# Transposed weights, 16-bit routing and a new order of matmul passes in a routed gate/up/down kernel

## Chip, cores and metric

One NeuronCore of one Trainium2 chip. The metric is the device time of one execution in microseconds; the median of three runs counts. A program's span is the time from its first to its last instruction in the trace.

## What is computed

There are 2048 tokens x of 512 numbers. Each token belongs to one of four experts by its token id. The expert's one 512x512 matrix (ctx) serves as Wg, Wu and Wd alike, so that z = h C^T is gate and up at once:

```python
h = layernorm(x)                              # no gain, no bias
e = min(clip(token_id, 0, 24999) // 6250, 3)
z = h @ ctx[e].T
y = (silu(z) * z) @ ctx[e].T
x = x + y
h2 = layernorm(x)
w = where(weight >= 0, 1, -1) * mean(abs(weight), over each output row)
out = x + h2 @ w.T + bias
```

All of it is float32.

## The kernel before, in words

**Routing (the head).** Token ids lie as 128 partitions x 16 chunks. VectorE compares them with the expert bounds (L462), TensorE sums with triangular masks (L678 to L683), and VectorE gets from the ranks a slot for every token in the order sorted by expert (L476). lane_i and tile_i (L479, L480) split it into row and tile; both are cast to float (L483, L484). tile_hot (L491) and lane_hot (one instruction a chunk of 128 elements: eight on VectorE, L494, three on POOL, L296, five on ScalarE by Abs and Relu, L409, L412) are one-hots, tile_val (L497) puts in the token's number, and sixteen matmuls (L801) make of them ps_slot, from which token_of (L510), the list of tokens in sorted order, is read. L500 to L507, ahead of token_of on VectorE, count the items of each expert. L513 to L541 then make the table of items: item_tile, item_expert and minus_in.

**Tiles and items.** The sorted tokens are 16 tiles of 128 rows, fetched by POOL's indirect DMAs (L247). An item is a pair of tile and expert; there are 19 (16 tiles and 3 possible borders). Item i takes its expert's weights by a run-time address (`bass.ds(expert * ...)`, L717).

**Weights in high and low parts.** Matmuls run in fp32r. Every operand A stands as A_hi + A_lo, and a product is hi*hi + hi*lo + lo*hi: three passes for each of four blocks of 128, twelve matmuls of 512 columns (`product`, L713). The weights come in as they lie in memory (nat, L214), TensorE transposes them by blocks (`prep`, L690: sixteen 32-bit transposes an expert), ScalarE copies ct_hi from PSUM (L343), VectorE subtracts for ct_lo (L548). Experts 0 and 1 are prepared in the head, 2 in item 0 and 3 in item 1 (PREPS). The signs of weight are made in natural layout in 16 bits (L618, item 2), transposed (item 3) and copied to half_sign by ScalarE (L385).

**One item.** ScalarE makes h (norm1, L349); TensorE transposes it to ps_hT; hT_hi (ScalarE), hT_lo (VectorE, `rest`, L561); product1 to ps_z; silu (L356); gate gives gu (L592); transpose_g; gT_hi (L360), gT_lo; product2 of the item before to ps_y; residual (L569). A tile whose items are all done gets statistics (`stats2`), h2 (L370), transpose2, h2T_hi, h2T_lo and product3 to ps_m (eight matmuls with half_sign, fixed addresses), five items (LAG) behind. Each engine's order is written out in its `body(i)`. TensorE's is product1(i), transpose1(i+1), transpose2(i-5), prep or signs, product2(i-1), transpose_g(i), product3(i-5); in items 5 and 6 (`late`) transpose2 is set in the middle of product2, after two of its four blocks.

**Around the head.** VectorE runs, behind the item table: ct_lo of expert 0 block 0, statistics of tile 0, ct_lo blocks 1 to 3, statistics 1, hT_lo, ct_lo of expert 1, statistics 2 (L631 to L638), then its body(0). TensorE runs a block of prep ahead of the slot matmuls, the rest behind them, then `warm(8)`, transpose1(0), `warm(7)` (L796 to L809); warm's matmuls write a bank that nobody reads. They wait for one ct_hi and two ct_lo (L698, L699), and product1 waits for hT_lo (L725). SP's queue loads token ids, experts 0 and 1; experts 2 and 3 once row tiles 0 and 1 are there; weight; bias (L209 to L215). POOL's order is three gathers, constants of item 0, a gather, constants 1, two gathers (L298 to L306), then its body.

Of the kernel before, what the change touches and what calls it, by code (L numbers as in the profile page):

```python
# [20 lines left out]
P = 128  # L21
LOG_P = 7
# [12 lines left out]
POOL_CHUNKS, ACT_CHUNKS = 3, 5  # L35
DVE_CHUNKS = NC - POOL_CHUNKS - ACT_CHUNKS
# [4 lines left out]
def xattn_ffn(nc, x, token_ids, ctx_w, weight, bias, out):  # L41
    f32, f32r, f16, i32 = mybir.dt.float32, mybir.dt.float32r, mybir.dt.float16, mybir.dt.int32
# [3 lines left out]
    with ctx:  # L46
# [7 lines left out]
        def bank(name):  # L54
# [4 lines left out]
        ps_prep = [bank("ps_prep0"), bank("ps_prep1")]  # L59
# [14 lines left out]
        ident, ident16 = sb("ident", [P, P]), sb("ident16", [P, P], f16)  # L74
# [78 lines left out]
        s_nat = [sem(f"s_nat{w}") for w in range(E + 1)]  # L153
        s_ident, s_filled, s_masks, s_iotas = sem("s_ident"), sem("s_filled"), sem("s_masks"), sem("s_iotas")
        s_prep_ps, s_prep_hi, s_prep_lo = sem("s_prep_ps"), sem("s_prep_hi"), sem("s_prep_lo")
        s_row_abs, s_alpha_dram, s_alpha = sem("s_row_abs"), sem("s_alpha_dram"), sem("s_alpha")
        s_sign16, s_sign_ps, s_sign = sem("s_sign16"), sem("s_sign_ps"), sem("s_sign")
        s_lane_off, s_lane_hot, s_table = sem("s_lane_off"), sem("s_lane_hot"), sem("s_table")
# [7 lines left out]
            "ones", "reached0", "reached_end", "reached1", "reached2", "reached3", "onehot", "chunk_sum",  # L166
            "rank", "first_i", "slot", "last_i", "lane_i", "tile_i", "first", "lane", "tile", "first_tile",
            "end_tile", "tile_hot", "lane_hot", "tile_val", "touched", "items_of", "from0", "from1", "from2", "from3",
# [4 lines left out]
        WEIGHT = E  # L173
# [7 lines left out]
        sign_banks = [*ps_prep, ps_m, ps_h2T]  # L181
        prep_banks = [*ps_prep, ps_z, ps_gT, ps_y, ps_m, ps_h2T, ps_prep[0]] + 2 * [*ps_prep, ps_m, ps_h2T]

        def prep_out(n, bank):

            return max((m + 1 for m in range(n) if prep_banks[m] is bank), default=0)
# [21 lines left out]
        def _(sp):  # L208
            sp.dma_start(tid[:], token_ids.rearrange("(p c) -> p c", p=P)).then_inc(s_tid, 16)  # L209
            for w in (0, 1, 2, 3, WEIGHT):  # L210
                if w in (2, 3):
                    sp.wait_ge(s_rows[w - 2], 16)
                src = weight if w == WEIGHT else ctx_w[w]
                sp.dma_start(nat[:, w], src.rearrange("(b p) d -> p b d", p=P)).then_inc(s_nat[w], 16)  # L214
# [9 lines left out]
        def _(pool):  # L224
            g = nc.gpsimd
            g.memset(before[:], 1.0).then_inc(s_filled, 1)
# [10 lines left out]
                            pattern=[[NC, E + 1]], channel_multiplier=-1).then_inc(s_masks, 1)  # L237
            g.affine_select(out=ident[:], in_=ident[:], compare_op=ALU.not_equal, fill=1.0, base=0,
                            pattern=[[-1, P]], channel_multiplier=1).then_inc(s_ident, 1)
            for table, pattern, by_lane in ((iota_lane, [[1, P]], 0), (iota_item, [[1, NIP]], 0),  # L240
                                            (token_no, [[1, NC]], NC), (lane_no, [[1, 1]], 1)):
                g.iota(table[:], pattern=pattern, base=0, channel_multiplier=by_lane,
                       allow_small_or_imprecise_dtypes=True).then_inc(s_iotas, 1)
# [91 lines left out]
        def _(act):  # L335
            a = nc.scalar

            def prep_hi(w, blocks=range(KD)):
                for k in blocks:
                    n = prep_no[w, k]  # L340
                    act.wait_ge(s_prep_ps, n + 1)
                    at = (w * KD + k) * D
                    a.activation(ct_hi[:, at:at + D], prep_banks[n][:], ACT.Copy).then_inc(s_prep_hi, 1)  # L343

            def norm1(j):
                tile = load(act, item_tile, j, NT - 1)
# [25 lines left out]
            def body(i):  # L372
# [48 lines left out]
            for i in range(LAST_ITEM):  # L421
                body(i)
# [428 lines left out]
```

## Time and profile before

| | |
|---|---|
| median of 3 runs | 193.89 us (193.79 to 194.16) |
| the profiled execution: its time | 193.76 us |
| its span | 192.0 us |
| TensorE busy (matmul) | 175.7 us, 923 matmuls |
| VectorE, POOL, ScalarE busy | 123.1, 104.5, 82.4 us |
| DMA | 14.37 MB, 75 GB/s in the mean |

Busy times of engines overlap. A busy TensorE counts matmuls from issue to modelled end, so their starts tell more than their durations. Idle time of an engine matters where the chain passes through it.

### The profile page before, as it was taken

To read this page: it belongs to the slowest core of one execution; us is meant where nothing else is said; L and a number is where in the kernel's file an instruction comes from. 1 tells how busy PE (TensorE), PEld (TensorE's weight loads), DVE (VectorE), ACT (ScalarE), POOL (GpSimd) and SP (SyncE) were. 2 spreads that over 40 slices of the span, in tenths; PEclk is the share of its full clock that TensorE was granted. 3 is DMA by queue.
4 is the path that set the end of the run, shared out by engine and by line. 5 is a ranking of instruction groups with operands and counts; after the bars stand their busy time and mean duration, and the time that the engine had idled before them with its cause. 6 is when DMAs were issued, how large, how long until landed. Compare 5 with 4: busy or idle time off the path is not lost.

```text
span 192.0 us, 3314 instructions
## 1 busy us (share of the span) xinstructions
PE 175.7 (92%) x923; PEld 145.1 (76%) x923; DVE 123.1 (64%) x257; ACT 82.4 (43%) x144; POOL 104.5 (54%) x168
## 2 busy tenths in 40 slices
PE   1589999999999999999999999999999999999740
PEld 0577988888888888888888888888888888888430
DVE  3987889565567485574848475655749474556860
ACT  3683576475445344252444434242534443141300
POOL 3668587622061937557383938466573837172630
PEclk9999999999999999999999999999999999999997
DMA  4759995520020010110101010110101010001021
GB/s 138 301 134 324 398 361 164 161 54 0 9 49 0 2 55 6 52 55 0 58 0 55 2 58 2 55 55 3 55 0 55 0 58 24 31 3 56 24 85 55
DMA packets 6176, 14.37 MB, mean 75 GB/s; under 512 B 1296, under 2 KB 1296, under 8 KB 6160
## 3 DMA queue, kind: packets, MB, share of 16 engines
q0 software_dynamic: 2560, 8.39, 12.6%
q1 hardware_dynamic: 3600, 5.78, 8.8%
q8 instruction: 9, 0.15, 0.3%
q14 instruction: 7, 0.06, 0.1%
HBM read 9.97 MB, written 4.20 MB: 74 GB/s over the span
## 4 chain that ended last, share of the span: by engine, by line
PE 87%; DVE 5%; DMA 3%; issue 1%; POOL 0%; ACT 0%; DVEq 0%
PE ps_z L719 9%; PE ps_z L720 9%; PE ps_z L721 9%; PE ps_y L719 9%; PE ps_y L720 9%; PE ps_y L721 9%; PE ps_m L750 7%; PE ps_m L751 7%; PE ps_gT L687 4%; PE ps_hT L687 4%; PE ps_h2T L687 4%; PE ps_prep L701 2%; DMA xs<-in_x,token_of 2%; PE ps_prep L687 1%; DMA tid<-in_token_ids 1%
## 5 line engine op out<-in xcount | busy, mean ns | idle before, releaser
L255 POOL TENSOR_SCALAR var<-mv 128x1 f32<-128x1 f32 x35 | 7.9, 225 | 60.2 <-DVE mv L576 51.8
L592 DVE SCALAR_TENSOR_TENSOR gu<-ps_z,rs_in,silu 128x512 f32<-128x512 f32 x19 | 14.3, 751 | 35.3 <-ACT silu L356 35.3
L356 ACT ACTIVATE silu<-ps_z,rs_in 128x512 f32<-128x512 f32 x19 | 13.1, 687 | 40.9 <-PE ps_z L721 40.0
L719 PE MATMUL ps_z<-ct_hi,hT_hi 128*128 x76 | 30.6, 403 | 0.0
L719 PE MATMUL ps_y<-ct_hi,gT_hi 128*128 x72 | 30.2, 419 | 0.0
L720 PE MATMUL ps_z<-ct_lo,hT_hi 128*128 x76 | 30.2, 397 | 0.0
L721 PE MATMUL ps_z<-ct_hi,hT_lo 128*128 x76 | 29.9, 393 | 0.0
L721 PE MATMUL ps_y<-ct_hi,gT_lo 128*128 x72 | 28.5, 395 | 0.0
L720 PE MATMUL ps_y<-ct_lo,gT_hi 128*128 x72 | 28.5, 395 | 0.0
L750 PE MATMUL ps_m<-half_sign,h2T_hi 128*128 128x512 f32 x60 | 24.9, 414 | 1.4 <-DVE h2T_lo L561 1.4
L751 PE MATMUL ps_m<-half_sign,h2T_lo 128*128 128x512 f32 x60 | 23.7, 395 | 0.0
L360 ACT ACTIVATE gT_hi<-ps_gT 128x512 fp32r<-128x512 f32 x18 | 10.8, 600 | 26.8 <-PE ps_gT L687 26.8
L257 POOL TENSOR_TENSOR rs<-var,minus_half 128x1 f32<-128x1 f32 x35 | 19.9, 568 | 2.9
L247 POOL DMA_INDIRECT xs<-in_x,token_of x16 | 16.3, 1017 | 5.1 <-issue 3.9
L275 POOL TENSOR_TENSOR xs<-xs,bias_bc 128x512 f32<-128x512 f32 x14 | 18.0, 1286 | 1.9 <-ACT h L370 1.9
L370 ACT ACTIVATE h<-xs,mv 128x512 f32<-128x512 f32 x16 | 11.6, 724 | 16.2 <-DVE mv L576 16.2
L569 DVE TENSOR_TENSOR xs<-ps_y,xs 128x512 f32 x18 | 12.4, 692 | 9.1 <-PE ps_y L721 9.0
L284 POOL TENSOR_TENSOR out_rows<-xs,scaled 128x512 f32<-128x512 f32 x14 | 18.0, 1286 | 0.0
L289 POOL DMA_INDIRECT out_rows_dram<-out_rows,token_of x14 | 15.7, 1121 | 4.0 <-POOL out_rows L284 4.0
L719 PEld LDWEIGHTS ps_z<-ct_hi,hT_hi 128*128 128x128 f32 x76 | 14.3, 188 | 3.6 <-issue 0.3
L721 PEld LDWEIGHTS ps_z<-ct_hi,hT_lo 128*128 128x128 f32 x76 | 14.3, 188 | 3.4
L720 PEld LDWEIGHTS ps_z<-ct_lo,hT_hi 128*128 128x128 f32 x76 | 14.3, 188 | 3.1
(161 smaller groups left out, 338.7 us busy)
## 6 DMA issues: line engine op xcount, KB each, us to landing
nat<-in_ctx_w SPq DMA_DIRECT2D x4, 1024.0 KB, 7.1
nat<-in_weight SPq DMA_DIRECT2D x1, 1024.0 KB, 12.8
xs<-in_x,token_of POOLq DMA_INDIRECT x16, 3.9
bias_bc<-in_bias SPq DMA_DIRECT2D x1, 256.0 KB, 12.4
alpha<-alpha_dram SPq DMA_DIRECT2D x1, 256.0 KB, 3.4
out_rows_dram<-out_rows,token_of POOLq DMA_INDIRECT x14, 2.9
tid<-in_token_ids SPq DMA_DIRECT2D x1, 8.0 KB, 1.6
alpha_dram<-row_abs SPq DMA_DIRECT2D x1, 2.0 KB, 10.9
```

The source lines that it names most:

```text
L247: pool.indirect_dma_start(out=xs[:, j * D:(j + 1) * D], out_offset=None, in_=x, in_offset=bass.IndirectOffsetOnAxis(ap=token_of[:, j:j + 1 ...
L257: g.tensor_tensor(rs[:, j:j + 1], var[:, j:j + 1], minus_half[:], ALU.pow).then_inc(s_rs, 1)
L275: g.tensor_tensor(tile_of(xs, j), tile_of(xs, j), bias_bc[:], ALU.add).then_inc(s_xb, 1)
L284: g.tensor_tensor(out_rows[half][:], tile_of(xs, j), scaled[:], ALU.add).then_inc(s_out, 1)
L289: pool.indirect_dma_start(out=out, out_offset=bass.IndirectOffsetOnAxis(ap=places, axis=0), in_=rows[:], in_offset=None).then_inc(s_scatte ...
L592: v.scalar_tensor_tensor(gu[:], ps_z[:], rs1_in[:, i:i + 1], silu[:], ALU.mult, ALU.mult)\
L687: last = t.transpose(ps[:, b * P:(b + 1) * P], src(b), identity[:])
L719: t.matmul(ps[:], hi[:, blk], c_hi, start=(k == 0), stop=False)
L720: t.matmul(ps[:], hi[:, blk], c_lo, start=False, stop=False)
L721: last = t.matmul(ps[:], lo[:, blk], c_hi, start=False, stop=(k == KD - 1))
L750: t.matmul(ps[:, cols], hi[:, blk], sign, start=(k == 0), stop=False)
L751: last = t.matmul(ps[:, cols], lo[:, blk], sign, start=False, stop=(k == KD - 1))
```

## The change

- The host passes ctx and weight transposed too (`ctx_t`, `weight_t`). raw holds ctx_t; ScalarE's and VectorE's prep read it directly. TensorE's prep and its sign transposes, and ScalarE's half_sign copies, are gone. VectorE makes half_sign in item 3 from weight_t, whose load is new; weight itself is still loaded, for its row means.
- Routing in 16 bits: lane and base (the slot without its lane bits) come from one bit operation each, without casts. tile_hot and tile_val are laid out tile by chunk; lane_hot is two tensors of 128 lanes x 8 chunks, each made by one VectorE instruction from iota_lane, which ScalarE spreads from a row that POOL makes first. POOL and ScalarE no longer make lane_hot. first_i, last_i, first, first_tile and end_tile move behind lane_hot.
- TensorE's fillers: three at the start, four after the rank matmuls, twenty after the slot matmuls, three after transpose1(0), of 16-bit zeros and 512 columns.
- Passes: all hi*hi, then all hi*lo, then all lo*hi. product1 and product2 wait for the high part at their start and for the low part only ahead of the last four. In items 5 and 6 transpose2 stands ahead of the last four.
- ScalarE's order in the head: prep of expert 0, half of expert 1, norm1(0) (without the wait for item_tile), hT_hi, norm1(1), the other half. VectorE waits for item_tile before its first ct_lo.

```diff
-    pool.wait_ge(s_iotas, 4)
-    pool.wait_ge(s_route, R["lane"])
-    for c in range(DVE_CHUNKS, DVE_CHUNKS + POOL_CHUNKS):
-        last = g.tensor_scalar(lane_hot[:, c], iota_lane[:], lane[:, c:c + 1], None, ALU.is_equal)
-    last.then_inc(s_lane_hot, 1)
...
     def prep_hi(w, blocks=range(KD)):
+        act.wait_ge(s_raw[w], 16)
         for k in blocks:
-            n = prep_no[w, k]
-            act.wait_ge(s_prep_ps, n + 1)
             at = (w * KD + k) * D
-            a.activation(ct_hi[:, at:at + D], prep_banks[n][:], ACT.Copy).then_inc(s_prep_hi, 1)
+            a.activation(ct_hi[:, at:at + D], raw[:, w, k], ACT.Copy).then_inc(s_prep_hi, 1)
...
+    a.activation(iota_lane[:], iota_row[:].unsqueeze(2).broadcast_to([P, P, HALF]), ACT.Copy)\
+     .then_inc(s_lane_iota, 1)
     prep_hi(0)
-    prep_hi(1)
-    act.wait_ge(s_item_tile, 1)
+    prep_hi(1, FIRST_HALF)
     norm1(0)
     act.wait_ge(s_hT_ps, 1)
     a.activation(hT_hi[:], ps_hT[:], ACT.Copy).then_inc(s_hT_hi, 1)
+    act.wait_ge(s_item_tile, 1)
     norm1(1)
+    prep_hi(1, SECOND_HALF)
...
+    step("lane", v.tensor_scalar(lane[:], slot[:], P - 1, None, ALU.bitwise_and))
+    step("base", v.tensor_scalar(base[:], slot[:], T - P, None, ALU.bitwise_and))
+    dve.wait_ge(s_iotas, 5)
+    dve.wait_ge(s_lane_iota, 1)
+    after("base")
+    step("tile_hot", v.tensor_tensor(tile_hot[:], iota_base[:], by_tile(base[:]), ALU.is_equal))
+    step("lane_hot0", v.tensor_tensor(lane_hot[0][:], iota_lane[:],
+                                      lane[:, 0:HALF].unsqueeze(1).broadcast_to([P, P, HALF]), ALU.is_equal))
+    after("tile_hot")
+    step("tile_val", v.tensor_tensor(tile_val[:], tile_hot[:], by_tile(token_no[:]), ALU.mult))
+    step("lane_hot1", v.tensor_tensor(lane_hot[1][:], iota_lane[:],
+                                      lane[:, HALF:NC].unsqueeze(1).broadcast_to([P, P, HALF]), ALU.is_equal))
...
+    if i == SIGNS:
+        dve.wait_ge(s_wt_raw, 16)
+        for k in range(KD):
+            v.tensor_scalar(half_sign[:, k], wt_raw[:, k], 0.0, -0.5, ALU.is_lt, ALU.add).then_inc(s_sign, 1)
...
     def product1(i, expert):
-        at_least(pe, s_hT_lo, i + 1)
+        pe.wait_ge(s_hT_hi, i + 1)
         at_least(pe, s_gu, i)
         if i < E:
+            pe.wait_ge(s_prep_hi, prep_no[i, KD - 1] + 1)
+        by_hi(ps_z, hT_hi, ct_hi, expert, start=True)
+        if i < E:
             pe.wait_ge(s_prep_lo, prep_no[i, KD - 1] + 1)
-        product(ps_z, hT_hi, hT_lo, expert).then_inc(s_z, 1)
+        by_hi(ps_z, hT_hi, ct_lo, expert)
+        pe.wait_ge(s_hT_lo, i + 1)
+        by_lo(ps_z, hT_lo, expert).then_inc(s_z, 1)
...
+    def product2(j, expert, between=None):
+        pe.wait_ge(s_gT_hi, j + 1)
         at_least(pe, s_x1, j)
+        by_hi(ps_y, gT_hi, ct_hi, expert, start=True)
+        by_hi(ps_y, gT_hi, ct_lo, expert)
+        if between is not None:
+            transpose2(between)
+        pe.wait_ge(s_gT_lo, j + 1)
+        by_lo(ps_y, gT_lo, expert).then_inc(s_y, 1)
...
+    pe.wait_ge(s_route, R["warm"])
+    warm(3)
...
+    warm(4)
+    pe.wait_ge(s_route, R["tile_val"])
+    for c in range(NC):
+        if c == HALF:
+            pe.wait_ge(s_route, R["lane_hot1"])
+        last = t.matmul(ps_slot, lane_hot[c // HALF][:, :, c % HALF], tile_val[:, :, c],
+                        start=(c == 0), stop=(c == NC - 1))
+    last.then_inc(s_slot_ps, 1)
     pe.wait_ge(s_ident, 1)
-    prep(0, range(1))
-    prep(0, range(1, KD))
-    prep(1)
-    warm(8)
+    warm(20)
+    pe.wait_ge(s_token_of, 1)
     transpose1(0)
-    warm(7)
+    warm(3)
```

`by_hi` and `by_lo` are four matmuls each, one a block k, with the moving operand at `expert * (KD * D) + k * D`; `warm(n)` is n matmuls of warm_src with itself into ps_warm.

## Rows read from the trace of the kernel before

**Rows 1.** The chain that ended last: by engine (page part 4), by line (the chain's query).

```profile
PE 87%; DVE 5%; DMA 3%; issue 1%; POOL 0%; ACT 0%; DVEq 0%
...
by line: PE ps_z L719 9.3%; PE ps_z L720 9.3%; PE ps_z L721 9.2%; PE ps_y L719 8.8%; PE ps_y L720 8.8%; PE ps_y L721 8.7%; PE ps_m L750 7.4%; PE ps_m L751 7.3%; PE ps_gT L687 4.3%; PE ps_hT L687 4.3%; PE ps_h2T L687 4.2%; PE ps_prep L701 1.
```

**Rows 2.** Timeline of the head, all engines: start, duration, engine, line, operation, tiles, [idle before].

```profile
4.61 0.17 DVE L480 TENSOR_SCALAR tile_i<-slot 128x16 int32<-128x16 int32 x1
...
5.17 0.43 DVE L491 TENSOR_TENSOR tile_hot<-tile,iota_item 128x256 f32<-128x256 f32 x1
...
7.31 0.26 DVE L500 TENSOR_TENSOR touched<-end_tile,first_tile 128x4 f32<-128x4 int32 x1
...
7.94 0.57 PE L801 MATMUL ps_hT<-tile_val,lane_hot 128*128 128x16 f16 x16 [0.16 <-DVE item_from L504]
...
8.55 0.17 DVE L510 CAST token_of<-ps_hT 128x16 int32<-128x16 f32 x1
```

**Rows 3.** Timeline, the first tile from its statistics to product 0.

```profile
12.61 0.69 DVE L555 BATCH_NORM_STATS2 bn<-xs 128x6 f32<-128x512 f32 x1 [0.67 <-DMA xs<-in_x,token_of]
...
13.43 0.66 DVE L548 TENSOR_TENSOR ct_lo<-ps_prep,ct_hi 128x512 fp32r<-128x512 f32 x1
...
14.20 0.73 ACT L349 ACTIVATE h<-xs,mv 128x512 f32 x1
...
14.24 2.10 PE L701 MATMUL ps_prep<-ct_hi 128*128 128x512 f32 x8 [0.95 <-DVE ct_lo L548]
...
16.17 0.60 PE L687 MATMUL ps_hT<-ident,h 128*128 128x128 f32 x4
...
16.81 0.60 ACT L419 ACTIVATE hT_hi<-ps_hT 128x512 fp32r<-128x512 f32 x1 [1.88 <-PE ps_hT L687]
...
17.43 0.69 DVE L561 TENSOR_TENSOR hT_lo<-ps_hT,hT_hi 128x512 fp32r<-128x512 f32 x1 [1.33 <-ACT hT_hi L419]
...
18.27 0.49 PE L719 MATMUL ps_z<-ct_hi,hT_hi 128*128 x1
...
20.43 0.68 DVE L555 BATCH_NORM_STATS2 bn<-xs 128x6 f32 x1
```

**Rows 4.** Timeline, gate and g transposes of item 0.

```profile
22.18 0.75 DVE L592 SCALAR_TENSOR_TENSOR gu<-ps_z,rs_in,silu 128x512 f32<-128x512 f32 x1 [0.84 <-ACT silu L356]
...
23.36 0.60 PE L687 MATMUL ps_gT<-ident,gu 128*128 128x128 f32 x4
```

**Rows 5.** Groups by line and form, VectorE: shapes, count | busy us, mean ns | idle before.

```profile
L618 DVE TENSOR_SCALAR sign<-nat 128x512 f16<-128x512 f32 x4 | 1.4, 416 | 0.0
```

**Rows 6.** Tile nat: weight transposes; count, ns min/median/max, first and last start.

```profile
L687 PE MATMUL ps_prep<-ident,nat x28: 272/273/454, 6.7 to 27.8; 128*128 128x128 f32 x28
```

**Rows 7.** Timeline of TensorE in item 3, the sign transposes and what follows.

```profile
41.71 0.61 PE L687 MATMUL ps_prep<-ident,sign 128*128 128x128 f16 x8
...
42.58 0.48 PE L719 MATMUL ps_y<-ct_hi,gT_hi 128*128 x1
```

**Rows 8.** DMA issues (page part 6): count, KB each, median us to landing.

```profile
nat<-in_ctx_w SPq DMA_DIRECT2D x4, 1024.0 KB, 7.1
nat<-in_weight SPq DMA_DIRECT2D x1, 1024.0 KB, 12.8
```

**Rows 9.** Timeline, transpose2 and its low part in item 5.

```profile
56.99 0.60 PE L687 MATMUL ps_h2T<-ident,h 128*128 128x128 f32 x4
...
58.26 0.69 DVE L561 TENSOR_TENSOR h2T_lo<-ps_h2T,h2T_hi 128x512 fp32r<-128x512 f32 x1 [0.77 <-ACT h2T_hi L365]
...
59.17 0.48 PE L750 MATMUL ps_m<-half_sign,h2T_hi 128*128 128x512 f32 x1
```

**Rows 10.** VectorE's two bias additions: count, ns min/median/max, first and last start.

```profile
L599 DVE TENSOR_TENSOR xs<-xs,bias_bc x2: 682/867/1052, 179.6 to 180.5; 128x512 f32<-128x512 f32 x2
```

**Rows 11.** Tile ps_y between 10 and 14, the same columns.

```profile
L687 PE MATMUL ps_y<-ident,nat x4: 384/421/421, 11.0 to 11.6; 128*128 128x128 f32 x4
```

**Rows 12.** Windows near the end: busy us per engine, granted clock after POOL, DMA.

```profile
187.00:189.00 2.00, 0.00 (x0) 0.00 (x0) 0.00 (x0) 0.00 (x0) 0.00 (x0) 1.00 0.34 131
```

More of the change, by code:

```diff
@@ L165, in xattn_ffn @@
         R = {name: n + 1 for n, name in enumerate((
[L166 to L168 removed]
+            "warm", "ones", "reached0", "reached_end", "reached1", "reached2", "reached3", "onehot", "chunk_sum",
+            "rank", "slot", "lane", "base", "tile_hot", "lane_hot0", "tile_val", "lane_hot1", "first_i", "last_i",
+            "first", "first_tile", "end_tile", "touched", "items_of", "from0", "from1", "from2", "from3",
             "shift", "shift_step", "at_least", "item_expert_f", "shift_at", "item_shift", "item_tile_f",
             "past_end", "item_row", "row_at_least", "row_expert", "in_item"))}
[L173 removed]
         PREPS = {0: 2, 1: 3}
@@ L179, in xattn_ffn, with by_tile @@
         prep_no = {wk: n for n, wk in enumerate(prep_order)}
[L181 to L186, printed above, removed]
         def tile_of(buf, j):
             return buf[:, bass.ds(j * D, D)]
+        def by_tile(ap):
+            return ap.unsqueeze(1).broadcast_to([P, NT, NC])
         def has(j, n):
@@ L472, in _ @@
                                          ALU.mult))
+            after("rank")
+            with nc.allow_low_precision(reason="whole numbers below 2^11"):
+                step("slot", v.tensor_reduce(slot[:], rank[:].rearrange("p e c -> p c e"), AX.X, ALU.add))
+            after("slot")
+            step("lane", v.tensor_scalar(lane[:], slot[:], P - 1, None, ALU.bitwise_and))
+            step("base", v.tensor_scalar(base[:], slot[:], T - P, None, ALU.bitwise_and))
+            dve.wait_ge(s_iotas, 5)
@@ L487, in _ @@
             step("end_tile", v.tensor_scalar(end_tile[:], last_i[:], LOG_P, None, ALU.logical_shift_right))
-            dve.wait_ge(s_iotas, 4)
-            after("tile")
-            step("tile_hot", v.tensor_tensor(tile_hot[:], tile[:].unsqueeze(2).broadcast_to([P, NC, NT]),
-                                             iota_item[:, 0:NT].unsqueeze(1).broadcast_to([P, NC, NT]), ALU.is_equal))
-            for c in range(DVE_CHUNKS):
-                last = v.tensor_scalar(lane_hot[:, c], iota_lane[:], lane[:, c:c + 1], None, ALU.is_equal)
@@ L495, in _ @@
-            step("lane_hot", last)
-            after("tile_hot")
-            step("tile_val", v.tensor_tensor(tile_val[:], tile_hot[:],
-                                             token_no[:].unsqueeze(2).broadcast_to([P, NC, NT]), ALU.mult))
             after("end_tile")
@@ L773, in body @@
                     transpose2(i - LAG)
[L774 to L789 removed]
+                if has(i - 1, NI):
+                    product2(i - 1, e_prev, i - LAG if late else None)
                 if has(i, NI):
@@ L822, in _ @@
             pe.wait_ge(s_gT_lo, NI)
-            product(ps_hT, hT_hi, hT_lo, e_18).then_inc(s_y, 1)
+            by_hi(ps_hT, hT_hi, ct_hi, e_18, start=True)
+            by_hi(ps_hT, hT_hi, ct_lo, e_18)
+            by_lo(ps_hT, hT_lo, e_18).then_inc(s_y, 1)
             start_product3(LAST_TILE - 2)
```

163 lines of the change are left out of this document (55 added, 108 removed).

## The prediction

> **What bounds the kernel.** I read the chain that ended last first. Nine tenths of the span hang on TensorE [rows 1], and that row's shares per group are those of the product, transpose and m passes. So time is won in two ways only: by starting the gap-free run of matmuls earlier, or by taking instructions out of it. Next I read the head in the timeline. It is a routing chain on VectorE up to token_of [rows 2], then the gather of the first tile, its statistics and the first transposes [rows 3], then the silu and gate of item 0, ahead of its g transposes [rows 4]. What is late there: h stands at 14.93 (14.20 + 0.73), but TensorE runs eight filler matmuls from 14.24, since these wait for the second ct_lo, so the transposes of h start at 16.17. After that ps_z waits for hT_lo (17.43 + 0.68 = 18.11) though hT_hi was there at 17.41. From 18.27 to the tail I find no wait of TensorE.
>
> **Routing, on the path.** Two casts go away, so tile_hot can start when the second bit operation ends: 4.61 + 0.17, about 4.80 instead of 5.17 [rows 2]. Then four 16-bit tensor-tensor operations run in order on VectorE: tile_hot 256 elements, half of lane_hot 1024, tile_val 256, the other half 1024, in all 2560. No row has such an operation in 16 bits. Bound from above: the 32-bit one takes 0.34 for 256 elements (5.17 to 5.51) and 0.60 for 512 (from 17.43 to 20.43 stand one hT_lo and four ct_lo, [rows 2, 3]), thus 1.02 ns an element and 0.08 an instruction: 2560 cost 2.93. From below: the sign operation, which writes 16 bits from one input, takes 0.42 where a 512-element 32-bit tensor-tensor takes 0.68 [rows 5], a difference of about 0.26, half of the 512 elements' time; by that rate the four cost 1.63. I take 1.63, since the layout keeps the innermost run contiguous in every operand, and leave 2.93 as a rival. The Trainium skill (VectorE: DVE Perf Modes, The perf-mode tier table) has 16-bit tensor_tensor at twice the 32-bit rate and no more; no run here shows it yet, and by it the sum is the one taken.
>
> So VectorE is through at 6.43. Behind it now come first_i, last_i, first, first_tile and end_tile, which before lay ahead of tile_hot; five at 0.09 (4.61 to 5.17 holds six such steps) and the 0.1 that touched waits for the last of them bring touched to 7.0 instead of 7.31. From touched to token_of it was 1.24, of which some 0.15 waited for the slot matmuls (7.94 + 0.57 = 8.51, [rows 2]). Those now start after tile_val, near 5.9, and end before 7.0, so they are off the path: token_of at 8.1 instead of 8.55. **Gain 0.45.** ScalarE's copy of iota_lane (1024 elements, hidden) and POOL's iotas end before 4.8; POOL is free for the gathers. The filler matmuls 3 and 4 lie in waits of TensorE; the rank matmul is not wanted before 3.1.
>
> **First tile.** Let t be the start of the first bn, 12.61 before [rows 3] and 12.16 now, as the gather takes as long as it did. On TensorE: bn and its aggregate 0.90, h 0.73, transposes, hT_hi: in the trace from the transposes' start to hT_hi's end is 1.24. So hT_hi is ready at t + 2.95 and product 0 starts on it; the ct_lo of expert 0 are there by t + 2.62, hT_lo by t + 4.05, both before the passes that want them. Twelve slots of 0.233 end it at t + 5.9; silu ends at t + 6.9. On VectorE, in its order: statistics 0.82 (12.61 to 13.43, [rows 3]), three ct_lo 1.80, statistics 0.82, hT_lo 0.61, four ct_lo of expert 1 2.40, statistics 0.82: t + 7.27. The second is later, so **VectorE, not TensorE, sets gate 0**: 19.43 instead of 22.18 [rows 4]. The g transposes follow 0.80 later, at 20.23; before, they stood at 23.36 behind sixteen weight transposes. **Gain 3.1, with the 0.45 in it.** TensorE idles about 1.9 ahead of them: the sixteen transposes taken out of item 0 give nothing of their own beyond this.
>
> **Later items.** Item 1 loses sixteen 32-bit transposes, whose slot is 0.109 (four are busy for 0.60, one alone for 0.27, [rows 3, 6]): **1.7**. Item 3 loses sixteen 16-bit ones, 41.71 to 42.58 [rows 7]: **0.9**. ScalarE's copies now read SBUF and need the raw weights of expert 2 at t + 7.2 = 19.4; their load is issued when row tile 0 has landed (t), and the median landing of such loads is 7.1 [rows 8], so there they are at about 19.3; gT_hi, queued behind these copies, has 0.8 to spare. VectorE's four sign operations (0.42 each, [rows 5]) move from item 2 to item 3, behind the load of weight_t, 1 MB more in the same SP queue. The weight's load is issued once row tile 1 has landed, at 15.2 at the latest (its statistics followed the three ct_lo from 13.43 without a wait, [rows 3]), and landed 12.8 later [rows 8]; with the 7.1 of a whole load more, an upper bound, weight_t is there at 35, and VectorE wants it near 38. Bias and alpha land later and are wanted first in items 4 and 6.
>
> **High parts first costs something** where transpose2 is set between passes (items 5 and 6). It moves from behind six matmuls to behind eight, so 0.47 later. Before, h2T started at 56.99, h2T_lo ended at 58.95, and ps_m started at 59.17 [rows 9]: 0.2 to spare. Now h2T_lo is 0.47 later against an unmoved ps_m: a stall of 0.25 to 0.3, plus up to 0.18 for a start from idle, twice. **Loss 0.6** (0.5 to 0.9). Elsewhere hi-first shortens only waits that the trace doesn't have; the tail is unchanged.
>
> **Sum:** 3.1 + 1.7 + 0.9 - 0.6 = 5.1. The profiled execution took 193.76 with a span of 192.03, and the median of the runs is 193.89, 0.1 above. 193.76 - 5.1 = 188.7. Own range 188.0 to 189.4: the stalls, 0.3 of the gather's landing, 0.3 of the small steps.
>
> **Rivals.** *16-bit operations at one element a cycle*: token_of 1.3 later, all behind it too: 190.0. For it: no row of a 16-bit tensor-tensor. Against: the sign row. 20%.
>
> *The early items stay bound by something else*: raw weights of expert 2 land later, or VectorE's queue (gate 1 behind four ct_lo, statistics, gT_lo) leaves TensorE waiting in item 1, so its 1.7 is not won: 190.4. For it: TensorE's work per item shrinks while VectorE's and the loads' doesn't. Against: by my count gate 1 is 1 us early. 12%.
>
> *VectorE slowed by POOL*: ct_lo now reads two SBUF operands where one was PSUM. The one pair of this kind beside POOL's elementwise work, bias added at 179.57, took 1.05 and 0.68 [rows 10]. POOL's constants beside the chain to gate 0 are busy some 2 us, on one column each; at 0.37 for a beat of half a microsecond, of which little applies to one column, up to 1.0: 189.6. 8%. The Trainium skill (GPSIMD Engine Reference, its table's row on SBUF interfaces) says that GpSimd contends with VectorE operations with two SBUF inputs; the long one of the pair agrees.
>
> *TensorE at the lower clock in item 0*, so that the fillers don't do what they are for. Before, f32 transposes took 421 ns until 11.6 and 272 later [rows 6, 11]; by these durations the level was 1.2 GHz until then and 2.4 after. Twenty fillers at the higher level take 4.8 (eight took 1.93) and end at 11.5; at the lower twice that, 16, past the 13.9 at which h is ready. With a rise by 11.8, as before, they end near 13.9. A whole product at 1.2 costs 2.8 more. Price 1.5 to 3: 191. Against: TensorE is busy earlier than before, and at the end the granted clock was still 1.00 in 187 to 189, over 2 us after the last matmul [rows 12], so the two idle stretches of up to 2.5 need not bring it down. 6%.
>
> *Slower, by wider matmul slots*: now every matmul of the 38 products needs a run-time address of its own, before two of three did. There are 456; from 5.1 / 456 = 11 ns each on, the kernel is slower, at 20 ns it takes 197.8. Against: in [rows 1] ps_m, with fixed addresses, has 7.4% of 192 over 60 matmuls, 0.237 each, and ps_z 9.3% over 76, 0.235: addresses are hidden now. 4%.
>
> **How the numbers follow.** Forecast 50%, the others as given: 20, 12, 8, 6, 4. The range runs from 187.6 (no stall in items 5 and 6, and 0.4 of luck in the head) to 190.7, which takes in the first three rivals. A difference of 0.2% (0.4 us) is what a measurement can tell from none. All cases but the last are faster, by 2.5 or more; the last I split 0.03 slower, 0.01 same, and a bad case of the clock adds 0.01 to same: 0.95, 0.02, 0.03.
>
> **What would show it.** Lane_hot halves of about 0.6 and token_of at 8.1; ps_z from about 15.2; an idle stretch of nearly 2 us ahead of the first g transposes, ended by gate 0; g transposes at 20.2; no wait from there to item 5; two waits of 0.3 for h2T_lo in items 5 and 6; ps_z slots of 0.23. It is wrong if lane_hot halves take 1.1, if ps_gT of item 0 starts after 21.5, or if TensorE waits in items 1 to 4.

## The result and the profile after

The changed kernel takes 189.60 us in the median of four runs (189.59 to 189.63), the kernel before in the same series 193.84 (193.74 to 194.16). The ratio is 0.978, with a 95% interval of 0.976 to 0.980: 4.2 us less. The forecast was 188.7, with a range of 187.6 to 190.7. The profiled execution has a span of 187.5 where it was 192.0, and its own time is 189.59.

The chain that ended last, by engine and by group, in the page after:

```profile
PE 83%; DVE 9%; DMA 3%; issue 1%; ACT 1%; DVEq 1%; POOL 1%
PE ps_y L688 18%; PE ps_z L688 18%; PE ps_z L693 9%; PE ps_y L693 8%; PE ps_m L729 8%; PE ps_m L730 7%; PE ps_gT L672 4%; PE ps_hT L672 4%; PE ps_h2T L672 4%; DMA xs<-in_x,token_of 2%; DVE ct_lo L529 2%; DVE bn L536 1%; PE ps_hT L688 1%; DMA tid<-in_token_ids 1%; DVE h2T_lo L542 1%
```

Against [rows 1], TensorE has 4 points fewer and VectorE 4 more. VectorE's ct_lo and bn stand there by name: the way to gate 0 leads over them. L688 holds both hi passes, hence its 18%.

The timeline of the changed kernel's head, from the second bit operation to the g transposes of item 0:

```profile
4.86 0.17 DVE L463 TENSOR_SCALAR base<-slot 128x16 int16<-128x16 int16 x1
...
5.16 0.29 DVE L467 TENSOR_TENSOR tile_hot<-iota_base,base 128x256 f16<-128x256 int16 x1
5.37 0.69 DVE L468 TENSOR_TENSOR lane_hot<-iota_lane,lane 128x1024 f16<-128x1024 int16 x1
5.97 0.28 DVE L471 TENSOR_TENSOR tile_val<-tile_hot,token_no 128x256 f16<-128x256 f16 x1
...
7.45 6.29 PE L656 MATMUL ps_warm<-warm_src 128*128 128x512 f16 x20
...
8.21 0.17 DVE L491 CAST token_of<-ps_hT 128x16 int32<-128x16 f32 x1
...
12.26 0.69 DVE L536 BATCH_NORM_STATS2 bn<-xs 128x6 f32<-128x512 f32 x1 [0.62 <-DMA xs<-in_x,token_of]
...
13.21 0.72 ACT L342 ACTIVATE h<-xs,mv 128x512 f32<-128x512 f32 x1 [2.59 <-DVE mv L538]
...
14.08 0.63 PE L672 MATMUL ps_hT<-ident,h 128*128 128x128 f32 x4 [0.34 <-ACT h L342]
...
14.74 0.60 ACT L401 ACTIVATE hT_hi<-ps_hT 128x512 fp32r<-128x512 f32 x1 [0.81 <-PE ps_hT L672]
...
15.83 1.19 PE L688 MATMUL ps_z<-ct_hi,hT_hi 128*128 x4 [0.48 <-ACT hT_hi L401]
...
19.00 0.69 ACT L349 ACTIVATE silu<-ps_z,rs_in 128x512 f32<-128x512 f32 x1 [1.33 <-PE ps_z L693]
19.39 0.18 DVE L538 BATCH_NORM_AGGREGATE mv<-bn 128x2 f32<-128x6 f32 x1
...
20.05 0.75 DVE L573 SCALAR_TENSOR_TENSOR gu<-ps_z,rs_in,silu 128x512 f32<-128x512 f32 x1 [0.47 <-ACT silu L349]
...
20.85 0.66 PE L672 MATMUL ps_gT<-ident,gu 128*128 128x128 f32 x4 [1.53 <-DVE gu L573]
```

The reader is to see four things. The halves of lane_hot take 0.60 from start to next start (5.37 to 5.97). The transposes wait for h (0.34), and no longer for fillers as in [rows 3]. Product 0 starts 0.49 after hT_hi's end (14.74 + 0.60 = 15.34), with nothing of the data late. And gate 0 starts at 20.05, though the silu had ended at 19.69 and the last statistics at 19.57: something that this view does not show stands there. TensorE idles 1.53 ahead of the g transposes.

TensorE's waits in the changed kernel, its longest (us in total, times, longest):

```profile
PE ps_gT L672 <- DVE gu L573: 1.5, 1, 1.5
PE ps_m L729 <- DVE h2T_lo L542: 1.4, 1, 1.4
```

The second is the tail's, and before has it too. In what follows product 0 is product1 of item 0, and gate 0 the gate of item 0. The start of product 1 (its first matmul in ps_z) tells where the time came from. Its gain from item to item, in us:

| item | before | after | gain so far | what came in |
|---|---|---|---|---|
| 0 | 18.27 | 15.83 | 2.44 | routing, no fillers in the way, hi pass |
| 1 | 23.71 | 21.26 | 2.45 | |
| 2 | 31.93 | 27.73 | 4.20 | +1.75, sixteen weight transposes of item 1 |
| 3 | 38.40 | 34.47 | 3.93 | -0.27, a wait in item 2 |
| 4 | 45.81 | 40.94 | 4.87 | +0.94, sixteen sign transposes |
| 6 | 61.12 | 56.63 | 4.49 | -0.39, h2T_lo in item 5 |
| 7 | 69.90 | 65.71 | 4.19 | -0.30, h2T_lo in item 6 |
| 18 | 164.60 | 160.43 | 4.17 | nothing any more |

The wait in item 2 is in the timeline of the same execution, TensorE and VectorE from 30 to 32:

```profile
30.40 0.69 DVE L550 TENSOR_TENSOR xs<-ps_y,xs 128x512 f32 x1
...
30.61 0.60 PE L672 MATMUL ps_hT<-ident,h 128*128 128x128 f32 x4
...
31.24 0.93 PE L688 MATMUL ps_y<-ct_hi,gT_hi 128*128 x3
```

Behind its transposes product 2 usually starts 0.36 after them (59.43 to 59.79). Here it takes 0.63, since ps_y is read by residual 0 until 31.09.

### The profile page after: what moved, and what is told of

It is laid out like the page before. It is cut to its first block, busy times and chain, and to the rows that moved or that the text cites. A ratio compares the mean times of both kernels' runs of the same rounds, so it can differ in the third digit from the quotient of the medians.

```text
span 187.5 us, 3155 instructions
## 1 busy us (share of the span) xinstructions
PE 173.7 (93%) x858; PEld 136.4 (73%) x858; DVE 122.7 (65%) x249; ACT 79.1 (42%) x135; POOL 106.6 (57%) x166
## 4 chain that ended last, share of the span: by engine, by line
PE 83%; DVE 9%; DMA 3%; issue 1%; ACT 1%; DVEq 1%; POOL 1%
PE ps_y L688 18%; PE ps_z L688 18%; PE ps_z L693 9%; PE ps_y L693 8%; PE ps_m L729 8%; PE ps_m L730 7%; PE ps_gT L672 4%; PE ps_hT L672 4%; PE ps_h2T L672 4%; DMA xs<-in_x,token_of 2%; DVE ct_lo L529 2%; DVE bn L536 1%; PE ps_hT L688 1%; DMA tid<-in_token_ids 1%; DVE h2T_lo L542 1%
## 5 line engine op out<-in xcount | busy, mean ns | idle before, releaser
L254 POOL TENSOR_SCALAR var<-mv 128x1 f32<-128x1 f32 x35 | 9.3, 265 | 52.1 <-DVE mv L557 50.2
L256 POOL TENSOR_TENSOR rs<-var,minus_half 128x1 f32<-128x1 f32 x35 | 21.3, 608 | 2.9
L688 PE MATMUL ps_z<-ct_hi,hT_hi 128*128 x76 | 21.4, 403 | 0.5 <-ACT hT_hi L401 0.5
L688 PE MATMUL ps_y<-ct_hi,gT_hi 128*128 x72 | 21.3, 417 | 0.0
L688 PE MATMUL ps_z<-ct_lo,hT_hi 128*128 x76 | 20.8, 396 | 0.0
L693 PE MATMUL ps_z<-ct_hi,hT_lo 128*128 x76 | 20.7, 394 | 0.0
L693 PE MATMUL ps_y<-ct_hi,gT_lo 128*128 x72 | 19.9, 397 | 0.0
L688 PE MATMUL ps_y<-ct_lo,gT_hi 128*128 x72 | 19.8, 397 | 0.0
L363 ACT ACTIVATE h<-xs,mv 128x512 f32<-128x512 f32 x16 | 11.6, 724 | 17.1 <-DVE mv L557 17.1
L550 DVE TENSOR_TENSOR xs<-ps_y,xs 128x512 f32 x18 | 12.4, 692 | 8.2 <-PE ps_y L693 8.1
L688 PEld LDWEIGHTS ps_z<-ct_lo,hT_hi 128*128 128x128 f32 x76 | 14.3, 188 | 3.4
L688 PEld LDWEIGHTS ps_z<-ct_hi,hT_hi 128*128 128x128 f32 x76 | 13.7, 188 | 3.8 <-issue 1.0
```

The lines of the kernel that those rows point to most:

```text
L256: g.tensor_tensor(rs[:, j:j + 1], var[:, j:j + 1], minus_half[:], ALU.pow).then_inc(s_rs, 1)
L688: t.matmul(ps[:], hi[:, k * P:(k + 1) * P], ct[:, bass.ds(expert * (KD * D) + k * D, D)], start=(start and k == 0), stop=False)
L693: last = t.matmul(ps[:], lo[:, k * P:(k + 1) * P], ct_hi[:, bass.ds(expert * (KD * D) + k * D, D)], start=False, stop=(k == KD - 1))
```

## Experiments: the changed kernel's own waits

**e1_t2_sooner: transpose 2 of items 5 and 6 between the two hi passes**, so 4 matmuls from the start and not 8.

```diff
                 by_hi(ps_y, gT_hi, ct_hi, expert, start=True)
-                by_hi(ps_y, gT_hi, ct_lo, expert)
                 if between is not None:
                     transpose2(between)
+                by_hi(ps_y, gT_hi, ct_lo, expert)
```

> The changed kernel with transpose2 of items 5 and 6 set behind four passes instead of eight. My theory: in the trace after, products 6 and 7 lose 0.39 and 0.30 against the trace before, because ps_m waits for h2T_lo; with the transposes 0.93 earlier both waits are gone, ps_z of item 7 starts 0.7 earlier and the kernel takes 188.9 instead of 189.6. Rival: the loss is the price of the new pass order in itself (run-time addresses, weight loads), then nothing changes, 189.6.

Measured: 188.84 (188.75 to 189.02), ratio 0.975 (0.973 to 0.976). Product 1 goes from 47.30 to 56.15 and 64.92, steps of 8.85 and 8.77 where the changed kernel has 9.23 and 9.08. The two losses of the table, 0.69, are gone. What follows: in these two items the price of the order of passes was a matter of where transpose 2 stands.

**e2_vector_load_sooner: VectorE's register load of the tile of item 3 ahead of three ct_lo.**

```diff
-                next_tile = load(dve, item_tile, i + 3, NT - 1) if has(i + 3, NI) else None
+                next_tile = tile_3 if i == 0 else load(dve, item_tile, i + 3, NT - 1) if has(i + 3, NI) else None
...
-            prep_lo(1)
+            prep_lo(1, range(1))
+            tile_3 = load(dve, item_tile, 3, NT - 1)
+            prep_lo(1, range(1, KD))
```

> The changed kernel with VectorE's register load of item_tile for item 0's body put between two ct_lo of expert 1, out of the stretch between the statistics and gate 0. My theory: in the trace after, VectorE was through with its statistics at 19.49 and silu was ready at 19.69, yet gate 0 started at 20.05, since a load of 0.3 and its register work stood ahead of it; without it gate 0 starts at 19.73 and the kernel is 0.3 faster, 189.3. Rival: the gate waits for POOL's rs_in or for silu itself, then 189.6.

Measured: 189.21 (188.97 to 189.30), ratio 0.976 (0.974 to 0.978). Gate 0 at 19.78, 0.03 behind the end of the silu (19.06 + 0.69). So what stood ahead of gate 0 in the changed kernel was the load of item_tile into a register. The changed kernel's full list of instructions, in which register work stands that the timeline leaves out, shows it: a load of 0.30 that starts at 19.41, beside the aggregate, which carries the last wait ahead of it, and register work of the bounds until 19.99. The kernel before has the same load, from 21.16 to 21.75, but hidden: its silu ended at 22.15.

**e3_tensor_loads_sooner: TensorE's two loads of item_expert ahead of the first transposes.**

```diff
+            pe.wait_ge(s_item_expert, 1)
+            e_first = {j: load(pe, item_expert, j, E - 1) for j in (0, 1)}
             transpose1(0)
             warm(3)
-            pe.wait_ge(s_item_expert, 1)
-            e_first = {j: load(pe, item_expert, j, E - 1) for j in (0, 1)}
```

> The changed kernel with TensorE's two register loads of item_expert ahead of the transposes of h instead of behind the three fillers. My theory: they held product 0 from 15.34 (hT_hi ready) to 15.83; now it starts at about 15.4, but gate 0 stays at 20.05, held by VectorE, so the time stays 189.6 within 0.1. Rival: TensorE's chain sets the gate, then 189.15.

Measured: 189.66 (189.50 to 189.77), ratio 0.979 (0.977 to 0.981): the changed kernel's time. Product 0 does start sooner (15.54, though its transposes start at 14.16 and not 14.08), but gate 0 stands at 19.97, behind its register load. A wait off the path was taken away, and nothing moved.

**e9_three_moves: the three together.**

> The three moves that were tried one by one stand together here: transpose 2 of items 5 and 6 between the two hi passes, VectorE's register load of tile 3 between two ct_lo operations, TensorE's two expert loads ahead of the first transposes. Theory (each wait sets the path in its own place, so the gains add, and a move that gained nothing alone can gain once the other is gone): 0.76 from the transposes, 0.39 from VectorE's load; with the load gone gate 0 waited for the silu at 19.78, and that now comes 0.3 sooner with product 0, so gate 0 at about 19.5 and another 0.2 to 0.3: 189.60 - 0.76 - 0.39 - 0.25 = 188.2 (188.0 to 188.5). Rival (the waits stand one behind the other and the first takes up what the second had): no better than the best of the three alone, 188.8; gate 0 at 19.8 still.

Measured: 188.27 (187.98 to 188.50), ratio 0.971 (0.970 to 0.972). The gains add: 1.3 together, against 1.15 for e1 and e2. Its timeline:

```profile
15.21 1.19 PE L690 MATMUL ps_z<-ct_hi,hT_hi 128*128 x4
...
18.40 0.69 ACT L349 ACTIVATE silu<-ps_z,rs_in 128x512 f32<-128x512 f32 x1 [0.93 <-PE ps_z L695]
...
19.18 0.18 DVE L538 BATCH_NORM_AGGREGATE mv<-bn 128x2 f32<-128x6 f32 x1
19.28 0.72 DVE L573 SCALAR_TENSOR_TENSOR gu<-ps_z,rs_in,silu 128x512 f32<-128x512 f32 x1
```

Gate 0 now follows the statistics with no gap, 7.22 behind the first bn (12.06), which is the prediction's t + 7.27. In e2 it stood 7.48 behind the first bn (12.30 to 19.78), held by the silu; the move of e3, worth nothing alone, lets the silu end at 19.09 here, so it is worth 0.26.

**e11_residual_sooner: in body 1, residual 0 ahead of the statistics of tile 4**, on top of e9.

```diff
-                if has(i + 3, NI):
+                if has(i + 3, NI) and i != 1:
                     stats1(i + 3, next_tile)
                 if has(i - 1, NI):
                     residual(i - 1, prev_tile)
+                if i == 1:
+                    stats1(i + 3, next_tile)
```

> As the kernel with the three moves, and in VectorE's body 1 alone residual 0 stands ahead of the statistics of tile 4. Theory (product 2 of item 1 waits some 0.27 us for ps_y's reader, residual 0, which stands behind the statistics on VectorE): the item 2 start loses no 0.27 us any more, 187.9 (187.7 to 188.2), 0.2 to 0.3 below the kernel with the three moves. Rival (statistics 4, now 0.7 us later, make h and the gate of item 4 late, or residual 0 has to wait for h 4 or product 2 anyway): no change or slower, 188.2 to 188.6.

Measured: 188.37 (188.11 to 188.87), ratio 0.972 (0.971 to 0.974), not below e9: the theory's gain did not come. Its timeline, VectorE and TensorE:

```profile
28.95 0.68 DVE L550 TENSOR_TENSOR xs<-ps_y,xs 128x512 f32 x1
...
30.08 0.60 PE L676 MATMUL ps_hT<-ident,h 128*128 128x128 f32 x4
...
30.44 1.18 PE L692 MATMUL ps_y<-ct_hi,gT_hi 128*128 x4
...
31.61 0.75 DVE L573 SCALAR_TENSOR_TENSOR gu<-ps_z,rs_in,silu 128x512 f32<-128x512 f32 x1 [0.59 <-ACT silu L349]
```

The wait in item 2 is gone (0.36 from transposes to ps_y), but item 3's product 1 stands 0.60 behind its g transposes (33.32 to 33.92) where e9 has 0.36. The release named beside the gate is not its cause: the silu had ended at 31.06. The full list of instructions shows the chain. VectorE's two tile loads for body 2 are held by the last wait issued ahead of them. In e9 that is the residual's (29.65), and the loads run from 29.72 to 30.93. With the order changed it is that of the aggregate (30.26), and they run from 30.28 to 31.49. So gate 2 starts at 31.61 and not 31.09. TensorE waits for it ahead of its own two loads, which run from 32.42 to 33.65, and product 1 comes behind them. What was won at residual 0 was paid at the register loads. Product 0 of this execution was 0.4 later as well (15.62 and 15.21): h was ready 0.15 later, and the last fillers held up the transposes for 0.37 behind it. The edit lies behind that.

**e12_seventeen: 17 fillers in place of 20**, on top of e9.

```diff
-            warm(20)
+            warm(17)
```

> The kernel with the three moves, with 17 fillers ahead of the first transposes in place of 20. Theory (the moment at which fillers go from slots of 0.43 to 0.22 differs by up to 1.3 us from execution to execution, and where it is late, twenty fillers end after h is ready and hold up the first transposes by up to 0.4; this is the scatter of 187.98 to 188.5): median 188.1 (187.9 to 188.3), highest no more than 188.3, the transposes start behind h and not behind a filler. Rival A (the scatter has another cause, and an idle stretch ahead of the transposes costs nothing): median and spread as with twenty, 188.0 to 188.5. Rival B (with three fewer the clock is lower in product 0 in some executions): spread upwards, some runs above 189.

Measured: 188.07 (188.05 to 188.41), ratio 0.971 (0.969 to 0.972). The intervals of e9 and this overlap: inconclusive on the gain. The theory had no run above 188.3, and two of the five are (188.35 and 188.41); late fillers are not what makes the one that was profiled slow. In it, the one of 188.41, the fillers' slots became short early (10.7), the fillers were through at 12.8 and the transposes waited 1.26 for h, and yet it was among the slow ones: its slot matmuls start at 6.32 where e9's start at 6.09. That 0.2 comes from ahead of them, 0.13 of it from the landing of the token ids (2.56 and 2.43). What the rest of the scatter is stays open. Seventeen fillers sufficed in this execution: product 0 ran at the short slots.

## Experiments: what each part is worth

**e4_no_fillers: all 30 fillers away** (they compute nothing that is read).

> The changed kernel without any of its 30 filler matmuls (they compute nothing that is read). My theory: TensorE then comes to the transposes of h at 1.2 GHz; they take 0.43 more, product 0 about 2.4 more until the clock rises, less 0.3 of slack ahead of gate 0: 2 to 3 slower, about 192. Rival: the clock is up anyway by 14, or the waits for VectorE swallow it: 189.6 to 190.

Measured: 191.39 (190.95 to 191.96), ratio 0.988 (0.986 to 0.991), 1.8 above the changed kernel. TensorE in its timeline:

```profile
13.93 1.09 PE L670 MATMUL ps_hT<-ident,h 128*128 128x128 f32 x4 [6.41 <-ACT h L342]
15.79 2.07 PE L686 MATMUL ps_z<-ct_hi,hT_hi 128*128 x4 [0.78 <-ACT hT_hi L401]
17.66 1.91 PE L686 MATMUL ps_z<-ct_lo,hT_hi 128*128 x4
19.36 1.46 PE L691 MATMUL ps_z<-ct_hi,hT_lo 128*128 x4
20.66 0.60 PE L670 MATMUL ps_hT<-ident,h 128*128 128x128 f32 x4
```

TensorE had been idle for 6.41, and four transposes are busy for 1.09, not 0.63. Product 0 takes 4.87 from its start to the transposes behind it, where the changed kernel has 2.89 (15.83 to 18.72). By the slots, about 0.45 a matmul in the first eight and 0.233 at the end, it began at 1.2 GHz and ended at 2.4. That is the fillers' worth: 1.6 at gate 0 (21.66 and 20.05) and as much at the end of the span (189.1 and 187.5).

**e6_weights_alone: the kernel before with transposed weights only.** The routing, the order of passes and the fillers are those of before; the fillers still wait for the second ct_lo.

```diff
+                act.wait_ge(s_raw[w], 16)
                 for k in blocks:
-                    n = prep_no[w, k]
-                    act.wait_ge(s_prep_ps, n + 1)
                     at = (w * KD + k) * D
-                    a.activation(ct_hi[:, at:at + D], prep_banks[n][:], ACT.Copy).then_inc(s_prep_hi, 1)
+                    a.activation(ct_hi[:, at:at + D], raw[:, w, k], ACT.Copy).then_inc(s_prep_hi, 1)
...
-            prep(0, range(1, KD))
-            prep(1)
```

> The kernel before with the transposed weights alone: no weight or sign transposes, all else as before. By transposes counted alone it wins 1.75 in item 1, 0.9 in item 3 and 0.4 ahead of the g transposes of item 0: 190.8. My theory now is that the weight transposes of the head also raised the clock: without them the eight fillers start at 1.2 GHz and take 3.6 instead of 1.9, the transposes of h 0.4 more, so only about 1.0 is won, 192.8. The trace should show fillers at about 0.43 each from 14.2.

Measured: 194.0 (193.07 to 194.23), ratio 0.999 (0.998 to 1.001). **No gain**, where I had expected one of 1: eighty transposes of weights and signs had left TensorE, and the time was that of before. The ten runs scatter more than those of the other kernels: six lie between 193.97 and 194.23, four between 193.07 and 193.57. The profile is of one of the six (194.03); what the four have otherwise no trace shows. TensorE in its timeline:

```profile
8.07 0.57 PE L779 MATMUL ps_hT<-tile_val,lane_hot 128*128 128x16 f16 x16 [4.01 <-DVE item_from L500]
...
14.43 3.75 PE L688 MATMUL ps_prep<-ct_hi 128*128 128x512 f32 x8 [5.78 <-DVE ct_lo L544]
...
17.98 1.05 PE L681 MATMUL ps_hT<-ident,h 128*128 128x128 f32 x4
...
20.84 0.40 PE L706 MATMUL ps_z<-ct_hi,hT_hi 128*128 x1
```

The eight fillers of [rows 3], busy for 2.10, take 3.75, since nothing ran from 8.6 to 14.4. The transposes of h start at 17.98, though h was there at 14.56, and product 0 starts 2.57 later than before (18.27). Items 0 and 1 give back 0.15 and 1.20, item 3 0.94: so this execution stays 0.28 behind (product 1 of item 18 at 164.88 and 164.60).

**e10_weights_and_fillers: e6 with fillers of zeros behind the slot matmuls.**

```diff
             last.then_inc(s_slot_ps, 1)
-            warm(8)
+            warm(18)
+            pe.wait_ge(s_token_of, 1)
             transpose1(0)
-            warm(7)
+            warm(3)
```

> The kernel before with the transposed weights alone, as in the run that gained nothing, and with them 18 fp16 fillers from zeros straight behind the slot matmuls in place of the 8 that waited for expert 0's weights. Theory (the weights alone gained nothing because TensorE stood idle from 8.6 to 14.4 us and the product of tile 0 ran at the lower clock, behind cold fillers): product 0 starts near 16.7 in place of 20.84, items 1 and 3 keep their gains of 1.2 and 0.9, so 193.85 - 1.5 - 1.3 - 0.9 = 190.1 (189.8 to 190.8). Rival (the weights' transposes were hidden all along, or the later waits take the gain up): 192.8 or more, even with product 0 early.

Measured: 190.24 (190.09 to 190.35), ratio 0.981 (0.980 to 0.983), as the theory had it. Product 0 at 16.91, item 2 at 29.27, item 4 at 42.22, so 1.36, 2.66 and 3.59 ahead of before, and 3.59 at the end. Of the change's 4.2, then, 3.6 come from the transposed weights with the fillers. The weights do not give that alone: with the fillers of before they are worth nothing (e6), and all fillers together are worth 1.8 in the changed kernel (e4). Not run: the kernel before with the new fillers and its own weights. Part of the 1.36 at product 0 comes from the place of the fillers, which no longer stand between h and its transposes, and that might be had without transposed weights.

**e5_old_passes: the changed kernel with the passes in the old order** (each block's three in a row, start on the low part, transpose 2 behind six).

> The changed kernel with the pass order of before (hi*hi, hi*lo, lo*hi block by block, waiting for the low part at the start, transpose2 after two of four blocks). My theory: product 0 waits for hT_lo at 16.35 instead of 15.83 and gate 0 comes 0.3 later, but the waits of 0.7 in items 5 and 6 are gone: 0.4 faster, 189.2. Rival: the new order is worth more in later items than I see, then it is slower than 189.6.

Measured: 189.66 (189.52 to 189.85), ratio 0.978 (0.976 to 0.980). **A miss**: I had expected 189.2. TensorE in its timeline:

```profile
16.56 0.49 PE L690 MATMUL ps_z<-ct_hi,hT_hi 128*128 x1 [1.15 <-DVE hT_lo L542]
...
25.67 0.50 PE L690 MATMUL ps_y<-ct_hi,gT_hi 128*128 x1 [0.22 <-DVE gT_lo L542]
```

Product 0 waits for hT_lo and starts 0.73 later, and that delays gate 0 by 0.41 (20.46 and 20.05) and product 1 of item 1, behind the next hT_lo, by 0.69 (21.95 and 21.26). In item 1 product 2 waits for gT_lo: from product 1 of item 1 to that of item 2 it is 6.98 where the changed kernel has 6.47. Behind item 2 this kernel is 1.2 later (28.93 and 27.73), or 0.96 at item 3 (35.43 and 34.47), as the wait for residual 0 is not there. Items 5 and 6 then cost 8.85 and 8.77 as before the change, which gives back 0.7, and the rest is 0.26 at the end (178.39 and 178.13). So in these two executions the new order is worth 1.0 in the first items and costs 0.7 in items 5 and 6, which another place for transpose 2 gives back (e1). In the medians, 189.66 and 189.60, the two orders can't be told apart.

**e7_no_weight_t_load: without the load of weight_t**; the signs are those of the weight as it lies, not transposed.

> The changed kernel without the load of weight_t: the signs are taken from weight as it lies, so the signs used are those of the transposed matrix and the load of 1 MB is left out. My theory: the load is hidden, 189.6 within 0.1. Rival: it slows the loads beside it (the median landing of a gather went from 3.9 to 6.1) and with them the early items, then 0.3 faster or more, 189.3.

Measured: 189.48 (189.39 to 189.52), ratio 0.977 (0.976 to 0.979). That is 0.12 below the changed kernel. In its trace the token ids landed 0.12 sooner (2.41 and 2.53), product 0 starts 0.15 sooner (15.68 and 15.83), and product 1 of item 18 0.20 sooner (160.23 and 160.43). So behind product 0 the load costs 0.05 at most: it is hidden. The DMA issues of the changed kernel (count, KB, median us to landing):

```profile
wt_raw<-in_weight_t SPq DMA_DIRECT2D x1, 1024.0 KB, 18.5
```

The load of wt_raw is issued from 15.22 on and lands near 34, under the 35 that was the bound.

**e8_lane_32bit: iota_lane in 32 bits**, so that each half of lane_hot has one 32-bit operand.

```diff
-        iota_row, iota_lane = sb("iota_row", [P, P], i16), sb("iota_lane", [P, P, HALF], i16)
+        iota_row, iota_lane = sb("iota_row", [P, P], i16), sb("iota_lane", [P, P, HALF])
```

> The changed kernel with iota_lane in float32, so that the two lane_hot operations of 1024 elements have a 32-bit input. My theory: each takes about 1.2 instead of 0.69 (starts 1.13 apart from the next instead of 0.60), token_of comes 1.05 later, and all behind it too: 190.7. Rival: something else (loads, VectorE's other work) sets the first tile, then less is lost, 190.0 or under.

Measured: 190.61 (190.50 to 190.71), ratio 0.983 (0.982 to 0.985). The two halves in its timeline, with tile_val between:

```profile
5.37 1.22 DVE L468 TENSOR_TENSOR lane_hot<-iota_lane,lane 128x1024 f16<-128x1024 f32 x1
6.50 0.28 DVE L471 TENSOR_TENSOR tile_val<-tile_hot,token_no 128x256 f16<-128x256 f16 x1
6.71 1.22 DVE L472 TENSOR_TENSOR lane_hot<-iota_lane,lane 128x1024 f16<-128x1024 f32 x1
```

1.13 from the first half to what follows, where the 16-bit one has 0.60: the half costs 0.53 more, twice, and token_of is at 9.27 and not 8.21. The end is 1.0 later, so the routing chain passes to the end one to one.

## Why the prediction was right, and where not

**Right in sign, in the range and in the main of the mechanism; 0.9 too low, and one of its own signs of being wrong came.** That sign is a wait of TensorE in items 1 to 4: there is one of 0.27, in item 2. Against 3.1 + 1.7 + 0.9 - 0.6 = 5.1 stand, from the table, 2.45 + 1.75 + 0.94 - 0.69 - 0.27 = 4.2.

- **Routing, forecast 0.45, measured 0.34.** The rate was right: 0.60 for 1024 elements and 0.21 for 256 against the 0.60 and 0.21 of the lower bound's sum; e8 shows what the rival would have cost. The Trainium skill (VectorE: DVE Perf Modes, The perf-mode tier table) has 16-bit tensor_tensor at twice the 32-bit rate, and the two distances, 0.60 and 1.13, agree. What was off is the start: tile_hot at 5.16, not 4.80, as the bit operations came later (base at 4.86, 0.25 behind the tile_i of [rows 2]; 0.13 of it the token ids' landing, 2.53 for the 2.40 of before) and tile_hot waits 0.13 for base besides. Of these 0.36 most came back uncounted: touched stands at 7.32 for the 7.0 of the working, but from it to token_of it is 0.89, for 1.1.
- **First tile, gate 0: the term that failed.** "The second is later, so VectorE, not TensorE, sets gate 0": that held, and the count of 7.27 is e9's 7.22. But the queue held one more step, the register load of item_tile, which the step's list did not have. Gate 0 came at 20.05 and not 19.43, the g transposes at 20.85 and not 20.23: 0.1 of it is t (12.26 for 12.16), the rest the load. The timeline leaves register instructions out; the code (`load`, in body) shows them. TensorE's own two loads held product 0 by 0.49, unseen too, but off the path until VectorE's was gone (e3, e9). So TensorE's side was counted too short as well: the silu ended at t + 7.43 (19.69), not at t + 6.9. That is later than the t + 7.27 counted for VectorE, and with VectorE's load moved away it is the silu that sets gate 0 (e2). That VectorE sets it held only through the load that the working left out; that much was luck.
- **Later items.** 1.75 and 0.94 for 1.7 and 0.9. The wait of 0.27 for residual 0 was not forecast: before, residual 0 ended at 33.17 and product 2 of item 1 started at 35.16, with sixteen transposes of weights ahead of it; 2.0 to spare became 0.1 too little.
- **High parts first.** "Loss 0.6" was 0.69. "Elsewhere hi-first shortens only waits that the trace doesn't have" was wrong: with the transposes gone the low part is late in item 1 in the old order (e5).
- **Rivals.** Lower clock in item 0: not seen with the fillers; without them its price was 1.8, in the 1.5 to 3 given. The argument against it from [rows 12] is weak, since the same column reads 1.00 over slots of 0.43 in e4. The early items did not stay bound by VectorE or the loads, but for the 0.27. POOL did not slow ct_lo: four take 2.40 from the first start to that of the next statistics (16.27 to 18.67), as counted. It was the other way round, ct_lo slowed POOL, and that cost nothing here (below). Slots of ps_z stayed at 0.233, so the addresses are hidden still.

## What to carry over

When work is taken off an engine, ask first what it had been doing for others: here the weight transposes kept TensorE's clock up, and their removal alone gained nothing. When a critical chain passes onto another engine's queue, count every instruction in that queue, register loads too; they are not in the timeline, and they run behind the last wait ahead of them. And test the small waits together as well as one by one: a move worth nothing alone let gate 0 come 0.26 sooner once its neighbour was gone (e9 beside e2).

## What the runs showed of the hardware

**The clock column does not show this slowness.** In e4 the first two matmuls of product 0 stand 0.59 apart and the next ones 0.43, up to 19.8, near twice the 0.233 of later ones, and the windows of that kernel (busy us of PE, PEld, DVE, ACT, POOL; granted clock; DMA share; GB/s) say:

```profile
16.00:20.00 4.00, 4.00 (x10) 3.13 (x11) 3.56 (x7) 1.74 (x3) 3.38 (x5) 1.00 1.00 366
```

Ten matmuls in 4 us at a granted clock of 1.00. The level there, 1.2 GHz, had to be read from the slots.

**Transposes raised the clock.** Before, TensorE ran weight transposes from 6.69 to 13.29, with the sixteen slot matmuls among them at 7.94. They took 421 ns (454 at most) up to those of [rows 11], whose last, at 11.6, took 384. The next four, from the same kernel's tile ps_m:

```profile
L687 PE MATMUL ps_m<-ident,nat x4: 272/272/280, 11.8 to 12.1; 128*128 128x128 f32 x4
```

The fillers behind them, from 14.24, stand 0.31 apart once and then at most 0.236. In e6 the transposes are out and the slot matmuls are still there; the same fillers, from 14.43, stand 0.43 apart to the end. The Trainium skill (TensorE: Matmul & The Clock Gate, Part 4: PE-mode transpose) has it that a transpose does not count as busy for the clock in the way of a matmul; for these float32 transposes the runs say otherwise, and they decide.

**When the clock rises differs between executions.** The twenty fillers, started within 7.2 to 7.5, went from slots of 0.43 to 0.216; the first short one started at 10.4 in e2, 11.2 in the changed kernel, 12.1 in e9, 12.4 in e3 and 12.7 in e11, with the same instructions of TensorE ahead of them. In e11 the transposes could start only at 14.24, 0.37 behind the end of h.

**A register load costs an engine 0.6**, 0.30 for the load and 0.3 for the check of its bounds, on VectorE and TensorE alike (19.41 to 19.99 in the changed kernel and 33.07 to 33.65 in e11).

**VectorE's subtraction of two SBUF operands slows POOL's small operations beside it, and is not slowed by them.** In the changed kernel ct_lo reads raw and ct_hi in SBUF, and takes 0.60 from start to start as before, when one operand was in PSUM. But POOL's operations on one column beside it are longer. The first line is from the kernel before, the second from the changed one:

```profile
14.66 0.20 POOL L263 TENSOR_TENSOR rs_in<-rs,minus_in 128x1 f32<-128x1 f32 x1
18.07 0.73 POOL L262 TENSOR_TENSOR rs_in<-rs,minus_in 128x1 f32<-128x1 f32 x1
```

Both ran beside ct_lo. Its two neighbours went from 0.24 and 0.58 to 0.67 and 0.88. In e6, where ct_lo reads SBUF as well, the pair beside it takes 0.50 and 0.86 (13.88, 14.46), and the next pair, with nothing on VectorE beside it, 0.26 and 0.58 (16.90, 17.24). None of this was on the path: rs_in 0 was there at 15.06, and the silu of item 0 started at 19.00.
